# One-hot pass of a graph network: products with H between the groups of builds instead of behind a quarter's builds

## Chip, core and metric

One core of a Trainium2 chip runs the whole program. The metric is the device time of one execution in microseconds (us). The engines of the core work from queues of their own and wait for one another by semaphores: TensorE (PE in the rows, its weight loads PEld), VectorE (DVE), ScalarE (ACT), GpSimd (POOL), and SyncE (SP), which issues DMAs.

## The reference

Two message-passing layers over 12,500 nodes with 96 features and 400,000 edges, sorted by their target node `dst`. The change lies in the first sum over the edges, which is `msg_sum` and `deg` of the first layer:

```python
h = jnp.maximum(_layernorm(x, axis=-1), 0.0)
# layer 0
msg_sum = jax.ops.segment_sum(h[src], dst, num_segments=N)
deg = jax.ops.segment_sum(jnp.ones_like(src, dtype=h.dtype), dst, num_segments=N)
neigh_mean = msg_sum / jnp.maximum(deg, 1.0)[:, None]
y = neigh_mean @ Wl.T + bl + h @ Wr.T          # then batch norm, relu
x = x + relu(batch_norm(y))
# layer 1: twice  segment_max(x[src] @ W_msg + edge_attr @ W_edge, dst) + x @ W_root + b
```

## The kernel before

The program has stages: a layer norm and the tables of the one-hot pass, the one-hot pass (the sum above), the dense part of the first layer, and two max passes over the edges, in which GpSimd gathers rows.

**The one-hot pass** reads no row of h per edge. The nodes lie as H, 125 partitions by 100 tiles (node = 100 p + t); `Hs` holds for each tile 289 columns: h in three bf16 parts of 96 and a column of ones. The edges are cut into 3125 chunks of 128. A pair is a chunk and a target node that occurs in it; 128 pairs are a block, and there are `VB` = 123 blocks. For each pair a build makes the count matrix of its source nodes: a product of two one-hot matrices over the chunk's 128 edges, of the partition p (128 columns, the weights) and the tile t (100 columns). So a block has 128 builds (line 849), each 128x128 by 128x100, into `pairs_ps`. ScalarE copies them to `Abuf` in bf16 (line 686). Then 100 products with H (line 866), one for each tile, with 128 columns of `Abuf` as weights and the 289 columns of `Hs`, sum up into `sum_ps`: 128 pairs by 289.

**Tiling in a block.** A quarter (`s`, four of them, `NSUB`) is 32 pairs, for which VectorE makes both one-hots in two instructions (`one_hots`, line 1126), into two alternating buffers. A group (`g`, `PAIRV` = 8) is eight builds, for which `pairs_ps` has two halves of two PSUM banks each. Group n waits on `s_evac` until the copy of group n-2 is done, and ScalarE's copy waits on `s_pair` for the group. A quarter has 4 groups, a block 16, numbered n.

**Stages over blocks.** At step b (`adjacency` on TensorE) the builds are those of block b and the products those of block b-1, out of the other `Abuf`. Its first product waits until all 16 copies of block b-1 are done (`s_evac`) and `sum_ps` is read (`s_sum`). TensorE also transposes `srcm` of block b+1 (`transposed`, line 837), and merges the sums of block b-2 that belong to one node (`same_node`, `joined`, lines 858 and 859) into `total_ps`, which ScalarE copies (line 694) and GpSimd writes out (line 592). In `adjacency` of before, a quarter's four groups come first, after the second quarter the transpose, after the fourth the merge, and then the quarter's 25 products.

**VectorE at step b** (`sparse`) does one-hots of quarters 0 and 1, `members(b + 1)` (lines 1103 to 1060: which edges belong to the pair's node; makes `srcm` and `cidx`), one-hots 2, `block_sums(b - 2)` (lines 1136 to 1146: `same_node` and `joined` after the merge of the block before, the sum of the three parts into `psums`), one-hots 3, and `split(b + 1)` (lines 1113 to 1117, p and t out of the transposed `srcm`). The one-hots of quarter s wait on `s_pair` until the builds of quarter s-2 are done.

**ScalarE at step b** (`evacuate`) makes 16 copies, then `convert(b + 2)` (line 679), then the copy of the total.

What sets the order is the program text alone: every engine runs its queue in order. The steps 0 to 124 run by `blocks`: two steps by hand, 59 turns of a loop of two, five by hand.

Of the kernel before, what the change touches and what calls it, by code (L numbers as in the profile page):

```python
# [25 lines left out]
P = 128  # L26
EP = E // P
NP = 125
TILES = N // NP
# [14 lines left out]
VS = 32  # L44
NSUB = P // VS
HV = 3 * D + 1
SW = D + 1
PAIRV = 8
# [19 lines left out]
def gnn_kernel(nc, x, src, src_row, dst, ea_main, ea_tail, ea_last, wlT, bl, wrT, gamma, beta,  # L68
               w1_msg, w1_edge, w1_root, b1, w2_msg, w2_edge, w2_root, b2, out):
    ctx = ExitStack()  # L70
    with ctx:
# [3 lines left out]
        def sem(name):  # L75
            return ctx.enter_context(nc.semaphore(name))
# [28 lines left out]
        Hs = arena[0:NP, 0:HSW].bitcast(BF16).rearrange("p (t d) -> p t d", t=TILES)  # L105
        Abuf = [w.bitcast(BF16).rearrange("p (k v t) -> p k v t", k=TILES // 4, v=P)
                for w in (arena[0:NP, HSW:HSW + AW], XA[0:NP, 0:AW])]
# [110 lines left out]
        sum_ps = [bank[4 + k][:, 0:HV] for k in range(2)]  # L218
# [44 lines left out]
        s_evac = sem("s_evac")  # L263
        s_S = sem("s_S")
        s_nb = [sem(f"s_nb{k}") for k in range(2)]
        s_part = sem("s_part")
        s_sum = sem("s_sum")
# [23 lines left out]
        s_oh = sem("s_oh")  # L291
# [121 lines left out]
        def there(b, first=0, last=VB - 1):  # L413

            return not isinstance(b, int) or first <= b <= last

        def wait(eng, on, value):

            if not isinstance(value, int) or value > 0:
                eng.wait_ge(on, value)  # L420
# [379 lines left out]
        def _(pe):  # L800
# [32 lines left out]
            def transposed(b):  # L833
                if there(b):
                    pe.wait_ge(s_srcm, b + 1)
                    wait(pe, s_pt, b)
                    nc.tensor.transpose(turn_ps, srcm[:, :], ident[:, :]).then_inc(s_turn, 1)

            def adjacency(b, h, odd):
                for s in range(NSUB):  # L840
                    if there(b):
                        pe.wait_ge(s_oh, b * (2 * NSUB) + 2 * s + 2)
                        for g in range(VS // PAIRV):
                            n = s * (VS // PAIRV) + g
                            wait(pe, s_evac, b * (P // PAIRV) + (n - 1))
                            for v in range(PAIRV):
                                e = g * PAIRV + v
                                at = v * P
                                last = nc.tensor.matmul(pairs_ps[n % 2][:, at:at + TILES],  # L849
                                                        ohp[s % 2][:, e // 2, :, e % 2],  # L850
                                                        oht[s % 2][:, e // 2, :, e % 2], start=True, stop=True)
                            last.then_inc(s_pair, 1)
                    if s == 1:
                        transposed(b + 1)
                    if s == NSUB - 1 and there(b - 2):
                        pe.wait_ge(s_sum, b - 1)
                        wait(pe, s_tcopy, b - 2)
                        nc.tensor.matmul(total_ps, same_node[:, :], psums[:, :], start=True, stop=False)
                        nc.tensor.matmul(total_ps, joined[:, :], total[1 - odd][:, :], start=False, stop=True) \
                            .then_inc(s_total, 1)  # L860
                    if there(b - 1):
                        if s == 0:
                            wait(pe, s_evac, b * (P // PAIRV))
                            wait(pe, s_sum, b - 2)
                        for t in range(s * (TILES // NSUB), (s + 1) * (TILES // NSUB)):
                            last = nc.tensor.matmul(sum_ps[1 - odd], Abuf[1 - odd][:, t // 4, :, t % 4], Hs[:, t, :],  # L866
                                                    start=t == 0, stop=t == TILES - 1)
                        if s == NSUB - 1:
                            last.then_inc(s_S, 1)

            pe.wait_ge(s_foh, 2)
            for j in range(FJ):
                last = nc.tensor.matmul(HIST, first_oh[0][:, j, 0:VB], first_oh[1][:, j, :], start=j == 0,
                                        stop=j == FJ - 1)
# [7 lines left out]
            for n, of in enumerate((early[3], early[5], early[7])):  # L882
                last = nc.tensor.transpose(bank[2][:, n * P:n * P + VB], of, ident[0:VB, 0:VB])
            last.then_inc(s_tabT, 1)
            transposed(0)
            pe.wait_ge(s_low, LB)
            pe.wait_ge(s_one, 1)
            blocks(pe, adjacency)

            def own_term(k, g):  # L890
# [57 lines left out]
            for k in (1, 2):  # L948
# [5 lines left out]
                if k == 1:  # L954
                    pe.wait_ge(s_upto, 1)
                    nc.tensor.matmul(bank[6][0:NP, 0:1], below[0:NP, 0:NP], upto[:, TILES - 1:TILES],
                                     start=True, stop=True).then_inc(s_prefix, 1)
# [404 lines left out]
```

## Time and profile before

| | us |
|---|---|
| median of 3 runs | 11,367.55 (11,366.66 to 11,369.53) |
| the profiled execution | 11,369.08 |
| its span in the profile | 11,367.3 |
| one-hot pass in that span | about 137 to 3031 |

The rows have the start or the busy time of instructions with their line in the kernel, the engine, the operation, output<-inputs by buffer name, and shapes. `x25` is 25 instructions in one row. In square brackets stands the engine's idle time before the row, and what ended it.

### The profile page before, as it was taken

The page shows a single profiled execution, that of the slowest core. Times are in us where ns is not written, and L with a number is a line of the kernel's source. Part 1 is how long each engine was busy: PE and PEld are TensorE (multiplying, and loading weights), DVE is VectorE, ACT ScalarE, POOL GpSimd, SP SyncE. Part 2 cuts the span into 40 slices and gives each one's busy share as a digit, 9 for nine tenths or more (in the row PEclk, how much of TensorE's full clock was granted, in tenths as well). Part 3 has the DMA queues.
Part 4 walks back from the last instruction along what each step waited for, and adds up shares of the span by engine and source line. Part 5 has one row for each costly group of instructions (what it writes and reads, how often), then busy time and mean ns, then how long its engine had stood idle before and what let it go on. Part 6 is the DMA issues. An engine that isn't in the chain of part 4 may idle for free.

```text
span 11367.3 us, 171173 instructions
## 1 busy us (share of the span) xinstructions
PE 4558.2 (40%) x33427; PEld 3358.7 (30%) x33427; DVE 5379.4 (47%) x11325; ACT 1908.6 (17%) x3131; POOL 6464.4 (57%) x6728
## 2 busy tenths in 40 slices
PE   4888888888752222222222222322222212222221
PEld 3777777777531111111111111211111111111110
DVE  7777777777543333333333333233333333333333
ACT  4555555555430000000000000100000000000000
POOL 2111111111017777777777777677777777777776
PEclk9999999999866666655665665566666656556565
DMA  1000000000112333333333333233233333333332
GB/s 36 10 10 10 10 10 11 10 10 10 40 36 89 95 95 91 94 91 96 96 94 94 91 93 96 75 95 90 89 95 95 92 95 90 96 96 96 92 94 79
DMA packets 385907, 792.42 MB, mean 70 GB/s; under 512 B 191418, under 2 KB 208768, under 8 KB 352208
## 3 DMA queue, kind: packets, MB, share of 16 engines
q0 software_dynamic: 214208, 332.02, 12.0%
q10 hardware_dynamic: 54368, 310.44, 7.4%
q1 hardware_dynamic: 117290, 149.49, 4.3%
q8 instruction: 16, 0.26, 0.0%
q14 instruction: 25, 0.20, 0.0%
HBM read 464.95 MB, written 327.92 MB: 70 GB/s over the span
## 4 chain that ended last, share of the span: by engine, by line
PE 21%; POOL 20%; ACTq 19%; issue 18%; DVE 9%; DMA 7%; ACT 5%; SPq 1%; DVEq 1%; POOLq 0%
POOL lower L603 19%; ACTq L438 14%; PE psum L866 14%; DVE lower L1205 6%; ACTq L434 4%; PE psum L849 4%; DMA states<-lower 4%; ACT arena L686 2%; ACT XA L686 2%; DMA lower<-table,idx 2%; DVE lower L1197 2%; PE psum L822 1%; PE psum L816 1%; POOL lower L612 1%; SPq L438 1%
## 5 line engine op out<-in xcount | busy, mean ns | idle before, releaser
L603 POOL DMA_INDIRECT lower<-table,idx x6120 | 5792.9, 947 | 2230.2 <-issue 1882.5
L938 PE MATMUL psum<-We,lower 128*128 128x384 f32 x3124 | 1623.4, 691 | 4097.2 <-DVE lower L1197 4085.7
L1197 DVE TENSOR_TENSOR lower<-lower,psum 128x384 f32<-128x384 f32 x1564 | 748.9, 547 | 4722.2 <-DMA lower<-table,idx 4722.1
L938 PEld LDWEIGHTS psum<-We,lower 128*128 128x128 f32 x3124 | 847.1, 281 | 4848.6 <-DVE lower L1197 4230.0
L1205 DVE SCALAR_TENSOR_TENSOR lower<-lower,mask 128x96 f32<-128x96 f32 x5988 | 1924.9, 321 | 210.9
L592 POOL DMA_INDIRECT sums_dram<-total,sidx x123 | 124.5, 1012 | 2393.6 <-ACT total L694 2371.5
L1126 DVE TENSOR_TENSOR lower<-ramp_p,p_of 128x4096 bf16<-128x4096 bf16 x492 | 1127.9, 2293 | 567.5 <-PE psum L849 567.4
L849 PE MATMUL psum<-lower 128*128 128x100 bf16 x15744 | 977.8, 209 | 373.4 <-ACT arena L686 182.3
L849 PEld LDWEIGHTS psum<-lower 128*128 128x128 bf16 x15744 | 802.5, 97 | 539.8 <-ACT arena L686 256.0
L816 PE MATMUL psum<-ident,work 125*96 125x125 f32 x500 | 116.1, 377 | 1962.8 <-ACT work L724 922.3
L1126 DVE TENSOR_TENSOR lower<-ramp_t,t_of 128x3200 bf16<-128x3200 bf16 x492 | 898.3, 1826 | 0.0
L686 ACT CAST arena<-psum 125x800 bf16<-125x800 f32 x992 | 749.8, 830 | 675.8 <-PE psum L849 675.8
L686 ACT CAST XA<-psum 125x800 bf16<-125x800 f32 x976 | 737.3, 830 | 666.4 <-PE psum L849 666.3
L702 ACT ACTIVATE mask<-same 128x24 f32 (+1 forms) x262 | 44.3, 216 | 4674.7 <-DVE carry L1209 4618.5
L866 PE MATMUL psum<-arena 125*128 125x289 bf16 x6200 | 822.8, 288 | 0.0
L866 PE MATMUL psum<-arena,XA 125*128 125x289 bf16 x6100 | 807.9, 288 | 0.0
L866 PEld LDWEIGHTS psum<-arena 125*128 125x128 bf16 x6200 | 704.7, 115 | 64.9
L866 PEld LDWEIGHTS psum<-arena,XA 125*128 125x128 bf16 x6100 | 681.9, 113 | 72.9
L816 PEld LDWEIGHTS psum<-ident,work 125*96 125x96 f32 x500 | 71.0, 169 | 2036.3 <-ACT work L724 937.4
L724 ACT ACTIVATE work<-XA,shift,rstd 125x96 f32 (+1 forms) x200 | 75.1, 454 | 1364.8 <-DVE carry L1209 1358.6
L715 ACT COPY work<-arena 125x384 f32 x25 | 12.8, 511 | 1385.5 <-DVE carry L1209 1385.5
L612 POOL DMA_INDIRECT lower<-states,lidx x200 | 200.7, 1004 | 64.9 <-issue 58.2
(194 smaller groups left out, 2282.7 us busy)
## 6 DMA issues: line engine op xcount, KB each, us to landing
states<-lower ACTq DMA_DIRECT2D x260, 1152.0 KB, 4.4
lower<-table SPq DMA_DIRECT2D x8320, 0.4 KB
lower<-table ACTq DMA_DIRECT2D x8320, 0.4 KB
lower<-in_ea_main SPq DMA_DIRECT2D x260, 384.0 KB, 5.7
lower<-table,idx POOLq DMA_INDIRECT x6120
XA<-in_x SPq DMA_DIRECT2D x10, 840.0 KB
table<-arena SPq DMA_DIRECT2D x12, 672.0 KB
nodebc<-nodes_dram SPq DMA_DIRECT2D x123, 64.0 KB, 2.8
```

Of the source, the lines that this page charges most:

```text
L434: _, node = nc.values_load_multi_w_load_instructions(rowidx[0:1, at:at + RN], engines=[on], min_val=0, max_val=N - 1, skip_runtime_bounds_ ...
L438: eng.dma_start(gbuf[1][at + r:at + r + 1, ROWU, :], table[bass.ds(node[r], 1), :]) \
L603: pool.indirect_dma_start(out=gbuf[b][:, n, :], out_offset=None, in_=table[:, :], in_offset=bass.IndirectOffsetOnAxis(ap=idx[b][:, n:n + 1 ...
L612: pool.indirect_dma_start(out=slot(s)[:, t, :], out_offset=None, in_=states[:, :], in_offset=bass.IndirectOffsetOnAxis(ap=lidx[s][:, t:t + ...
L686: nc.scalar.copy(Abuf[odd][:, :, n * PAIRV:(n + 1) * PAIRV, :].rearrange("p k v t -> p v k t"), pairs_ps[n % 2][0:NP, :].rearrange("p (v c ...
L816: last = nc.tensor.transpose(bank[b][0:D, t * NP:(t + 1) * NP], tile(t), ident[0:NP, 0:NP])
L849: last = nc.tensor.matmul(pairs_ps[n % 2][:, at:at + TILES], ohp[s % 2][:, e // 2, :, e % 2], oht[s % 2][:, e // 2, :, e % 2], start=True, ...
L866: last = nc.tensor.matmul(sum_ps[1 - odd], Abuf[1 - odd][:, t // 4, :, t % 4], Hs[:, t, :], start=t == 0, stop=t == TILES - 1)
L938: nc.tensor.matmul(bank[q][:, 0:4 * D], ea_q[b][:, q, :], We[k][:, :], start=True, stop=True).then_inc(s_q[k], 1)
L1126: tt(to[s % 2], of[:, :].rearrange("p (w v) -> p w v", v=2).unsqueeze(1) .to_broadcast([P, VS // 2, w, 2]), values[odd][:, s * VS:(s + 1) ...
L1197: tt(rows, rows, bank[q][:, 0:n * D], ALU.add).then_inc(s_qadd[k], 1)
L1205: stt(out=row, in0=before, scalar=mask[b][:, n:n + 1], in1=row, op0=ALU.add, op1=ALU.max) \
```

## The change

In `adjacency` the products with H of step b now stand between the groups of builds: behind group n come the tiles from 100 n / 16 to 100 (n+1) / 16, six or seven of them, seven behind each fourth group. The transpose of `srcm` stands ahead of the third quarter, the merge behind the last products. The waits stay, one for one: the first product still waits on `s_evac` and `s_sum`, now behind the block's first group.

```diff
             def adjacency(b, h, odd):
                 for s in range(NSUB):
-                    if there(b):
-                        pe.wait_ge(s_oh, b * (2 * NSUB) + 2 * s + 2)
-                        for g in range(VS // PAIRV):
-                            n = s * (VS // PAIRV) + g
+                    if s == 2:
+                        transposed(b + 1)
+                    for g in range(VS // PAIRV):
+                        n = s * (VS // PAIRV) + g
+                        if there(b):
+                            if g == 0:
+                                pe.wait_ge(s_oh, b * (2 * NSUB) + 2 * s + 2)
                             wait(pe, s_evac, b * (P // PAIRV) + (n - 1))
...
                             last.then_inc(s_pair, 1)
-                    if s == 1:
-                        transposed(b + 1)
+                        if there(b - 1):
+                            if n == 0:
+                                wait(pe, s_evac, b * (P // PAIRV))
+                                wait(pe, s_sum, b - 2)
+                            for t in range(n * TILES // (P // PAIRV), (n + 1) * TILES // (P // PAIRV)):
+                                last = nc.tensor.matmul(sum_ps[1 - odd], Abuf[1 - odd][:, t // 4, :, t % 4],
+                                                        Hs[:, t, :], start=t == 0, stop=t == TILES - 1)
+                            if n == P // PAIRV - 1:
+                                last.then_inc(s_S, 1)
                     if s == NSUB - 1 and there(b - 2):
                         pe.wait_ge(s_sum, b - 1)
                         wait(pe, s_tcopy, b - 2)
...
-                    if there(b - 1):
-                        if s == 0:
-                            wait(pe, s_evac, b * (P // PAIRV))
-                            wait(pe, s_sum, b - 2)
-                        for t in range(s * (TILES // NSUB), (s + 1) * (TILES // NSUB)):
-                            last = nc.tensor.matmul(sum_ps[1 - odd], Abuf[1 - odd][:, t // 4, :, t % 4], Hs[:, t, :],
-                                                    start=t == 0, stop=t == TILES - 1)
-                        if s == NSUB - 1:
-                            last.then_inc(s_S, 1)
```

TensorE's queue in the loop of two steps, the first quarter of a block and the head of the second, before (the first eight builds of a group stand in two rows where the first one waits; `arena,XA` are the buffers of the products):

```order
L407 UNCONDITIONAL_BRANCH
L407 ISA
L420 ISA [waits s_oh]
L849 MATMUL psum<-lower 128x100 [waits s_evac]
L849 MATMUL psum<-lower 128x100 x7
...
L420 REGISTER_ALU
L849 MATMUL psum<-lower 128x100 [waits s_evac]
L849 MATMUL psum<-lower 128x100 x7
L866 MATMUL psum<-arena,XA 128x289 [waits s_sum,s_evac]
L866 MATMUL psum<-arena,XA 128x289 x24
L842 REGISTER_ALU
```

and in the changed kernel, the same place:

```order
L407 UNCONDITIONAL_BRANCH
L407 ISA
L420 ISA [waits s_oh]
L852 MATMUL psum<-lower 128x100 [waits s_evac]
L852 MATMUL psum<-lower 128x100 x7
L861 MATMUL psum<-arena,XA 128x289 [waits s_sum,s_evac]
L861 MATMUL psum<-arena,XA 128x289 x5
L852 MATMUL psum<-lower 128x100 [waits s_evac]
L852 MATMUL psum<-lower 128x100 x7
L861 MATMUL psum<-arena,XA 128x289 x6
```

The first product, with its wait for the copies of the block before, moved from behind four groups to behind one.

TensorE's queue at the end of a block, before:

```order
L849 MATMUL psum<-lower 128x100 [waits s_evac]
L849 MATMUL psum<-lower 128x100 x7
L856 REGISTER_ALU
L858 MATMUL psum<-psums,same_node 128x97 [waits s_tcopy,s_sum]
L859 MATMUL psum<-total,joined 128x97
L866 MATMUL psum<-arena,XA 128x289 x25
L842 ISA
L420 ISA [waits s_oh]
```

and in the changed kernel:

```order
L852 MATMUL psum<-lower 128x100 [waits s_evac]
L852 MATMUL psum<-lower 128x100 x7
L861 MATMUL psum<-arena,XA 128x289 x7
L866 REGISTER_ALU
L868 MATMUL psum<-psums,same_node 128x97 [waits s_tcopy,s_sum]
L869 MATMUL psum<-total,joined 128x97
L847 ISA
L420 ISA [waits s_oh]
```

The merge moved from ahead of the block's last products to behind them. The queues of the other four engines keep their order.

## Rows read from the trace of the kernel before

**Rows 1.** The page, the 40 slices: busy tenths of TensorE.

```profile
PE   4888888888752222222222222322222212222221
```

**Rows 2.** Timeline, TensorE, first and last products; start us, us, engine line operation.

```profile
156.93 4.42 PE L866 MATMUL psum<-arena 125*128 125x289 bf16 x25
...
3016.18 9.62 PE L866 MATMUL psum<-arena 125*128 125x289 bf16 x75
```

**Rows 3.** Timeline, TensorE, one block.

```profile
1500.06 0.29 PE L837 MATMUL psum<-ident,srcm 128*128 128x128 f32 x1
1500.19 3.31 PE L866 MATMUL psum<-arena,XA 125*128 125x289 bf16 x25
1503.34 0.90 PE L849 MATMUL psum<-lower 128*128 128x100 bf16 x16
1504.78 0.54 PE L849 MATMUL psum<-lower 128*128 128x100 bf16 x8 [0.55 <-ACT arena L686]
1505.51 0.54 PE L849 MATMUL psum<-lower 128*128 128x100 bf16 x8 [0.19 <-ACT arena L686]
1505.89 3.31 PE L866 MATMUL psum<-arena,XA 125*128 125x289 bf16 x25
...
1511.60 0.42 PE L858 MATMUL psum<-psums,same_node 128*128 128x97 f32 x2
...
1512.08 3.31 PE L866 MATMUL psum<-arena,XA 125*128 125x289 bf16 x25
...
1523.51 0.29 PE L837 MATMUL psum<-ident,srcm 128*128 128x128 f32 x1
```

**Rows 4.** Table of stretches: busy us of each engine, granted clock, DMA share, GB/s.

```profile
161.00:3016.00 2855.00, 2492.84 (x28366) 2193.51 (x28365) 2256.61 (x2541) 1524.92 (x2189) 401.38 (x359) 1.00 0.04 10
...
1500.06:1523.51 23.45, 20.48 (x238) 17.98 (x236) 18.61 (x21) 12.54 (x19) 3.34 (x3) 1.00 0.03 10
```

**Rows 5.** Waits from 161 to 3016 us: us in total, times, longest.

```profile
DVE lower L1126 <- PE psum L849: 567.4, 485, 2.2
PEld psum L849 <- ACT arena L686: 253.8, 488, 0.8
PEld psum L849 <- ACT XA L686: 253.2, 486, 0.8
```

**Rows 6.** Timeline, ScalarE, in the same block.

```profile
1503.90 3.02 ACT L686 CAST arena<-psum 125x800 bf16<-125x800 f32 x4 [2.81 <-PE psum L849]
...
1512.53 0.41 ACT L679 CAST sdf<-sdg 128x256 f32<-128x256 int32 x1
```

**Rows 7.** Groups by line, 161 to 3016 us: busy, mean ns, idle before.

```profile
L849 PE MATMUL psum<-lower 128*128 128x100 bf16 x15584 | 963.8, 208 | 362.2 <-ACT XA L686 181.1 <-ACT arena L686 181.1
...
L686 ACT CAST arena<-psum 125x800 bf16<-125x800 f32 x976 | 737.4, 830 | 665.4 <-PE psum L849 665.4
```

**Rows 8.** Timeline, VectorE, in the same block.

```profile
1500.26 2.29 DVE L1126 TENSOR_TENSOR lower<-ramp_p,p_of 128x4096 bf16<-128x4096 bf16 x1 [0.41 <-PE psum L849]
...
1504.21 0.28 DVE L1113 TENSOR_SCALAR rounded<-psum 128x128 f32<-128x128 f32 x1
...
1504.79 0.29 DVE L1117 SCALAR_TENSOR_TENSOR t_of<-p_of,psum 128x128 bf16<-128x128 bf16 x1
...
1515.78 0.27 DVE L1103 TENSOR_SCALAR member<-sdf,node_of 128x128 f32<-128x128 f32 x1
...
1516.30 0.15 DVE L1060 COPY cidx<-chunk_of 128x1 int32 x1
...
1521.94 0.28 DVE L1136 TENSOR_SCALAR same_node<-nodebc,node_of 128x128 f32<-128x128 f32 x1
...
1523.14 0.14 DVE L1146 COPY sidx<-put_at 128x1 int32 x1
```

**Rows 9.** Timeline, VectorE, at the start of the pass.

```profile
149.69 0.29 DVE L1117 SCALAR_TENSOR_TENSOR t_of<-p_of,psum 128x128 bf16<-128x128 bf16 x1
150.01 2.29 DVE L1126 TENSOR_TENSOR lower<-ramp_p,p_of 128x4096 bf16<-128x4096 bf16 x1
```

## The prediction

> **What bounds the kernel now.** I read the page first, to see which part of the 11,367.3 us span has TensorE at work: in nine of the first ten of its 40 slices TensorE is busy to eight tenths, and from the thirteenth on mostly to two [rows 1]. The edit touches only the first part, the one-hot pass. Its steady stretch begins with the first products with H at 156.93 us and ends where 75 products follow one another at 3016.18 us, when no builds are left [rows 2]. That is 2859.25 us. A period is the distance between two transposes of `srcm`, 1500.06 and 1523.51: 23.45 us for a block of 128 pairs [rows 3]. So the stretch holds 2859.25 / 23.45 = 121.9 periods; I take 122.
>
> Next, the table of stretches: from 161 to 3016 us TensorE is busy 2492.84 of 2855 us (87%), VectorE 2256.61 (79%), ScalarE 1524.92 (53%), at a granted clock of 1.00, the upper level [rows 4]. No engine is full, so a cycle of waits sets the pace. The waits of that stretch name it [rows 5]: VectorE waits for builds 567.4 us (485 times, so at each one-hot), and TensorE's weight loads wait for ScalarE's copies 253.8 + 253.2 = 507.0 us (974 times, twice a quarter). ScalarE's copies into one of the two `Abuf` alone wait 665.4 us for builds [rows 7].
>
> One quarter in order of time shows why [rows 3]. Sixteen builds (two groups of eight) start at 1503.34 and run without a gap, since both halves of `pairs_ps` are empty. The third group starts only at 1504.78, because ScalarE must first empty the half that it overwrites, the fourth at 1505.51. Then 25 products start at 1505.89. They last 3.15 us, as those from 1500.19 to 1503.34 do. In that time ScalarE finishes its copies and then has nothing to do: it idled 2.81 us before the one that starts at 1503.90 [rows 6]. TensorE and ScalarE take turns where they could overlap. The chain of waits would say the same; the start times say it with less work.
>
> **The change part by part.** It adds no TensorE operation and removes none: 128 builds, 100 products, one transpose and the two-part merge stay, only their order changes. The program order of the other four engines is the same, so no DMA issue, no `s_put`, no node load moves on its own queue.
>
> *The work itself.* Per block, by start times [rows 3]: eight builds 1505.51 to 1505.89 = 0.38 us, but this group restarts after a wait. Sixteen in a row are busy 0.90 us, and a last build ends about 0.21 us after its start (mean 208 ns [rows 7]), so the pitch is (0.90 - 0.21) / 15 = 0.046 us and a group is 0.37 us. Twenty-five products take 3.15 us, 0.126 each. The transpose takes 0.13 (1500.06 to 1500.19), the merge 0.48 (1511.60 to 1512.08). The sum without waits is 16 x 0.37 + 4 x 3.15 + 0.13 + 0.48 = 19.13 us, and with 0.38 it is 19.29. I take 19.2. Alternation might cost something at each switch, and the rows have both switches: products to builds at 1503.34 and builds to products at 1505.89 stand inside these times, without a gap. There are now 16 such pairs instead of 4, with 0.37 and 0.79 us (6.25 x 0.126) on each side.
>
> *What the moved products hide.* A group and its products take 0.37 + 0.79 = 1.16 us. Group n needs the copy of group n-2. That copy starts when group n-2 ends and takes 0.83 us (mean [rows 7]), about 0.9 with the handing over. Group n begins 2 x 1.16 - 0.37 = 1.95 us after the end of group n-2, so the copy is done 1.0 us early. ScalarE's 16 copies, conversion and total take 12.54 us of a block [rows 4], far below 19.2. The wait of the third and fourth group, 507.0 / 122 = 4.16 us a block by the rows of waits, goes to nothing; by the sum of the work it is 23.45 - 19.2 = 4.25 us.
>
> *What is late next at the start of a block.* The first six products of a block now stand behind one group instead of four, and they wait for all 16 copies of the block before. From the end of the last group to them TensorE has 7 products (0.88), the merge (0.48) and one group (0.37), 1.73 us; the last copy needs about 0.9. Slack is 0.8 us, so I cost this at nothing. If ScalarE were late by its conversion too (0.41 us [rows 6]), there would still be 0.4.
>
> *The merge, moved behind the last products.* It waits for VectorE's `psums`, which is ready before `sidx` ends at 1523.28, while the merge that reads it comes some 12 us later (as 1511.60 follows 1500.06 [rows 3, 8]). Behind it stands the next block's first group, which does not need it; ScalarE's copy of `total` (0.25 us) now falls at the block's border, where the first new group takes 0.37 us, so ScalarE's first copy starts perhaps 0.1 us late against 1.0 us of slack. Only at the very end does it show: VectorE makes `same_node` after the merge, and before this ran beside 25 products [rows 2]. This adds about 0.5 us once.
>
> *VectorE.* One-hots of quarter q+2 may be written when the builds of quarter q are done. These now end at 3 x 1.16 + 0.37 + 0.2 = 4.05 us of a quarter of 4.63 us, instead of about 2.75 (1503.34 to 1505.89 and 0.2) of 5.7. So VectorE gets its buffer back late. Its own work by start times: four pairs of one-hots at 3.95 us (1500.26 to 1504.21), `split` 0.87 (1504.21 to 1505.08), `members` 0.67 (1515.78 to 1516.45), `block_sums` 1.34 (1521.94 to 1523.28), together 18.7 us [rows 8]. Laid beside TensorE's 19.2 with quarters starting at 0, 4.63, 9.4 and 14.0, the one-hots of the third quarter run 4.05 to 8.0, `block_sums` to 9.3, those of the fourth to 13.3 (due at 14.0), `split` to 14.2, those of the next first quarter to 18.2 (due at 19.2), and the next second quarter's to 22.1 (due at 23.8). Nothing is late, but the margins are 0.7 to 1.7 us, and VectorE goes from 79% to 97% busy. I take TensorE as the bound.
>
> *The sum.* 122 x 4.25 = 518.5 us, from the profiled execution's 11,369.1 us: 10,850.6. The median of the runs shown, 11,367.6, lies 1.5 us below that execution; so 10,849. With 4.16 it is 10,860, with 4.32 it is 10,841. The stages after the pass start earlier and are otherwise untouched.
>
> **The rivals.**
>
> *TensorE's clock.* For the forecast: at 87% busy the clock stays at 1.00 for 2855 us [rows 4]. Against it: no long stretch shows TensorE at nearly 100%, which is what the change brings; the 75 products at the end of the pass take 9.62 us, 0.128 each with the tail of the last, as fast as in the quarters [rows 2], but that is short. The mechanism: the denser load makes the grant fall. Each tenth of clock costs 19.2 / 0.9 - 19.2 = 2.1 us a block. The gain is gone at 19.2 / 23.45 = 0.82; below that the kernel is slower. With a grant of 0.75 in the pass a block takes 25.6 us, and the time is 11,369 + 122 x 2.15 = 11,630. A mean of 1.00 over the stretch leaves the lower level no room in the kernel before.
>
> The Trainium skill ("TensorE: Matmul & The Clock Gate", the part on the clock gate) describes a peak-current limiter that holds a die at 13/16 of the full clock under dense matmuls, once three of its cores run them. By that figure a block would take an estimated 23.6 us and the change would bring nothing; this kernel runs on one core, and the trace shows no such grant in the pass, so this case has the 0.01 of the time left as it is.
>
> *VectorE becomes the bound.* The 18.7 us are 97% of TensorE's time. Seams between its pieces, hidden now by waits, would then show. The nearest row puts them near zero: at the start of the pass a one-hot starts at 150.01 when `t_of` ended at 149.98, a seam of 0.03 [rows 9]. From above, four seams of 0.41 us (the shortest wait before a one-hot [rows 8]) make 20.4 us. Then the gain is 122 x 3.05 = 372 us and the time 10,995. Half of that is 19.6 us a block, and 10,900.
>
> *The order does not change what TensorE does.* If the waits came from something other than the two halves of `pairs_ps`, they would stay, and the time would be about 11,367. Against it: the waits before the third and fourth group end with ScalarE's copies 974 times of 974 [rows 5], and the new order puts 0.79 us of work into each.
>
> **How the numbers follow.** My forecast, TensorE as the bound at 19.1 to 19.5 us a block, gets 0.78 and gives 10,837 to 10,886. VectorE as the bound (19.5 to 20.4) gets 0.15. The clock gets 0.05, of which 0.01 still faster, 0.01 level, 0.03 slower. No effect gets 0.02. About 0.2% (23 us) is what a measurement can tell: faster 0.94, same 0.03, slower 0.03. The predicted time is 10,849. The range takes 10,825 (19.0 us a block) below and 10,970 (20.2 us) above, which leaves out a slow VectorE and the clock.
>
> **What would show it.** In the changed profile: the distance between two transposes 19.1 to 19.5 us; TensorE's waits for ScalarE in the pass near 0 instead of 507; no idle of ScalarE above about 0.4 us; VectorE's waits for builds from 567 down to 60 or less; a grant of 1.00. If VectorE bounds, TensorE's loads wait for the one-hots at the head of a quarter, and a block is 19.6 us or more. If the start of a block stalls, the wait stands once per block, before the first product. The clock rival shows as a grant under 1.00 and products further apart than 0.126 us.

## The result, and the profile after

| | before | changed |
|---|---|---|
| median us | 11,367.1 (11,363.89 to 11,369.53, 4 runs) | 10,833.8 (10,828.5 to 10,838.31, 4 runs) |
| ratio | | 0.9529, 95% interval 0.9518 to 0.9541 |
| span in the profile | 11,367.3 | 10,826.8 |

The kernel is 533 us faster. The prediction was 10,849, with a range of 10,825 to 10,970.

The page's slices, busy tenths of TensorE, against [rows 1]: eight tenths have become nine (which stands for 90% and more), and the fall to two tenths comes one slice earlier, at the twelfth instead of the thirteenth (a slice is 271 us here and was 284).

```profile
PE   4999999996322222222222223322222222222220
```

The table of stretches (busy us of PE, PEld, DVE, ACT and POOL, granted clock, DMA share, GB/s), against [rows 4]:

```profile
161.00:2480.00 2319.00, 2319.00 (x28315) 2145.59 (x28312) 2232.73 (x2540) 1674.19 (x2185) 804.14 (x357) 1.00 0.04 12
```

TensorE is busy all of the 2319 us, at a granted clock of 1.00. VectorE is busy 96% of it, ScalarE 72%. The fifth engine, GpSimd, has gone from 401 to 804 us; the last section comes back to that.

The timeline of TensorE over one block, against [rows 3]:

```profile
1501.00 0.27 PE L837 MATMUL psum<-ident,srcm 128*128 128x128 f32 x1
1501.11 0.53 PE L852 MATMUL psum<-lower 128*128 128x100 bf16 x8
1501.48 0.93 PE L861 MATMUL psum<-arena 125*128 125x289 bf16 x6
1502.24 0.53 PE L852 MATMUL psum<-lower 128*128 128x100 bf16 x8
...
1510.40 0.36 PE L868 MATMUL psum<-psums,same_node 128*128 128x97 f32 x2
1510.59 0.39 PE L869 MATMUL psum<-total,joined 128*128 128x97 f32 x2
1510.82 0.53 PE L852 MATMUL psum<-lower 128*128 128x100 bf16 x8
1511.19 0.92 PE L861 MATMUL psum<-arena,XA 125*128 125x289 bf16 x6
...
1520.11 0.27 PE L837 MATMUL psum<-ident,srcm 128*128 128x128 f32 x1
```

No row has a wait in brackets. Eight builds take 0.37 us (1501.11 to 1501.48), six products 0.76 (1501.48 to 1502.24), and the merge 0.42 (1510.40 to 1510.82). From transpose to transpose it is 19.11 us here. Over all blocks between 300 and 2450 us the mean distance is 19.09 us, and in the kernel before it was 23.45. That is 4.36 a block, and 122 blocks make 532 us: the whole of the 533. The ends of the pass in the two profiles agree: the last merge ends at 3031.04 us before and at 2499.39 now, 531.7 us apart. Behind the pass the two executions differ by another 9 us (8336 and 8327), within the 8324 to 8339 of all the runs below.

The waits from 161 to 2480 us (us in total, times, longest), against [rows 5], are all that is left there of ScalarE's, VectorE's and TensorE's:

```profile
ACT arena L686 <- PE psum L852: 312.2, 972, 0.5
ACT XA L686 <- PE psum L852: 304.6, 913, 0.5
...
DVE lower L1127 <- PE psum L852: 44.2, 123, 1.0
ACT total L694 <- PE psum L869: 25.4, 120, 0.5
...
DVE lower L1127 <- DVE t_of L1118: 12.6, 58, 0.2
```

The two rows in which TensorE's loads waited for ScalarE (507 us) are gone. ScalarE now waits before nearly every copy (1885 times where it was 487), each time a little (0.5 us at most). Its timeline, against [rows 6]:

```profile
1501.68 0.83 ACT L686 CAST XA<-psum 125x800 bf16<-125x800 f32 x1 [0.53 <-PE psum L852]
1502.81 0.83 ACT L686 CAST XA<-psum 125x800 bf16<-125x800 f32 x1 [0.30 <-PE psum L852]
```

### The profile page after: what moved, and what is told of

The parts are those of the page before. It is cut to its first block, busy times and chain, and to the rows that moved or that the text cites. A ratio compares the mean times of both kernels' runs of the same rounds, so it can differ in the third digit from the quotient of the medians.

```text
span 10826.8 us, 171173 instructions
## 1 busy us (share of the span) xinstructions
PE 4382.5 (40%) x33427; PEld 3313.4 (31%) x33427; DVE 5348.1 (49%) x11325; ACT 2060.8 (19%) x3131; POOL 6856.5 (63%) x6728
## 4 chain that ended last, share of the span: by engine, by line
PE 24%; POOL 21%; ACTq 20%; issue 15%; DVE 10%; DMA 7%; ACT 1%; DVEq 1%; SPq 0%; POOLq 0%
POOL lower L603 21%; ACTq L438 15%; PE psum L861 14%; PE psum L852 7%; DVE lower L1206 6%; ACTq L434 5%; DMA states<-lower 4%; DMA lower<-table,idx 2%; DVE lower L1198 2%; PE psum L822 1%; PE psum L816 1%; POOL lower L612 1%; DMA lower<-states,lidx 0%; PE psum L911 0%; DMA arena<-in_dst 0%
## 5 line engine op out<-in xcount | busy, mean ns | idle before, releaser
L592 POOL DMA_INDIRECT sums_dram<-total,sidx x123 | 301.2, 2449 | 1460.6 <-ACT total L694 1446.3
L852 PE MATMUL psum<-lower 128*128 128x100 bf16 x15744 | 1051.7, 208 | 11.7 <-DVE lower L1127 8.9
L852 PEld LDWEIGHTS psum<-lower 128*128 128x128 bf16 x15744 | 936.5, 98 | 84.3 <-issue 5.5
L861 PE MATMUL psum<-arena 125*128 125x289 bf16 x6200 | 941.3, 288 | 0.0
L861 PE MATMUL psum<-arena,XA 125*128 125x289 bf16 x6100 | 928.1, 288 | 0.0
L686 ACT CAST arena<-psum 125x800 bf16<-125x800 f32 x992 | 820.0, 827 | 323.5 <-PE psum L852 323.2
L686 ACT CAST XA<-psum 125x800 bf16<-125x800 f32 x976 | 807.5, 827 | 310.5 <-PE psum L852 307.9
L861 PEld LDWEIGHTS psum<-arena 125*128 125x128 bf16 x6200 | 647.4, 115 | 47.0
L861 PEld LDWEIGHTS psum<-arena,XA 125*128 125x128 bf16 x6100 | 623.3, 113 | 56.3
L567 POOL DMA_INDIRECT sdg<-in_src,cidx x123 | 344.2, 2798 | 103.9 <-DVE cidx L1061 67.0
```

The costliest lines, as they stand in the source:

```text
L567: pool.indirect_dma_start(out=sdg[odd][:, n, :], out_offset=None, in_=of, in_offset=bass.IndirectOffsetOnAxis(ap=cidx[odd][:, :], axis=0)) \
L592: pool.indirect_dma_start(out=sums_dram[:, :], out_offset=bass.IndirectOffsetOnAxis(ap=sidx[odd][:, :], axis=0), in_=total[odd][:, :], in_ ...
L686: nc.scalar.copy(Abuf[odd][:, :, n * PAIRV:(n + 1) * PAIRV, :].rearrange("p k v t -> p v k t"), pairs_ps[n % 2][0:NP, :].rearrange("p (v c ...
L852: last = nc.tensor.matmul(pairs_ps[n % 2][:, at:at + TILES], ohp[s % 2][:, e // 2, :, e % 2], oht[s % 2][:, e // 2, :, e % 2], start=True, ...
```

## Experiments

Each ratio is to the kernel before, run beside it on the same chip. The changed kernel itself was run again only beside e9, e11 and e12, as e10; e1 to e4 and e5 to e8 ran on two other chips, so their times stand against 10,834 us only within several us (before took 11,359.9 us beside e1 to e4 and 11,368.6 beside e5 to e8), and the length of a block is the surer comparison. "A block" is the mean distance of two transposes of `srcm` between 300 and 2450 us.

**e1: products behind every second group.**

```diff
-                            if n == 0:
+                            if n == 1:
                                 wait(pe, s_evac, b * (P // PAIRV))
...
-                            for t in range(n * TILES // (P // PAIRV), (n + 1) * TILES // (P // PAIRV)):
+                            for t in range((n - 1) * TILES // (P // PAIRV) if n % 2 else 0, (n + 1) * TILES // (P // PAIRV) if n % 2 else 0):
```

> The changed kernel with 12 or 13 products behind every second group instead of 6 or 7 behind each. Theory A (the gain is ScalarE's copies hidden under products, no more): between group n and group n+2 there are still 1.57 us of products, more than the two copies need beyond the builds (0.83 + 0.73), so TensorE waits nowhere, 19.1 us a block, 10,834 us within 20. Rival B (only products between every two groups hide a copy): the second copy of each two is not covered and waits of about 0.3 us return in front of half the groups, 8 x 0.3 = 2.4 us a block, about 11,120 us.

Measured: 10,820.0 us (10,818.9 to 10,823.1), ratio 0.9525 (0.9509 to 0.9541), a block 19.04 us. TensorE waits nowhere between 200 and 2450 us. With two halves of `pairs_ps`, two groups may follow one another freely; it is the third in a row that waits. The finest interleaving is not needed.

**e2: two quarters of four in the old order.**

```diff
-                            for t in range(n * TILES // (P // PAIRV), (n + 1) * TILES // (P // PAIRV)):
+                            behind = (n, n + 1) if s % 2 == 0 else (n - 3, n + 1) if g == 3 else (0, 0)
+                            for t in range(behind[0] * TILES // (P // PAIRV), behind[1] * TILES // (P // PAIRV)):
```

> The changed kernel with quarters 1 and 3 in the order of before (four groups, then 25 products), quarters 0 and 2 interleaved. Theory A: half of the waits come back, 2 x 1.08 = 2.2 us a block, so 10,834 + 122 x 2.2 = 11,100 us, and TensorE's loads wait for ScalarE about 490 times instead of 974. Rival (the gain comes from the start of a block or the moved merge, which stay as changed here): 10,834 us.

Measured: 11,090.6 us, ratio 0.9763 (0.9747 to 0.9779), a block 21.23 us, 2.14 more than the changed kernel: 1.07 for each old quarter. Of its waits from 200 to 2450 us:

```profile
PEld psum L852 <- ACT arena L686: 110.3, 212, 0.7
PEld psum L852 <- ACT XA L686: 110.3, 212, 0.7
```

That is 424 waits in 106 blocks, four a block, where before had eight.

**e3: the merge back ahead of the last quarter's products.** The merge moves into the loop over groups, behind the builds of the 13th group and ahead of the last 25 products:

```diff
+                        if n == P // PAIRV - 4 and there(b - 2):
+                            pe.wait_ge(s_sum, b - 1)
+                            wait(pe, s_tcopy, b - 2)
+                            nc.tensor.matmul(total_ps, same_node[:, :], psums[:, :], start=True, stop=False)
...
-                    if s == NSUB - 1 and there(b - 2):
...
```

> The changed kernel with the merge of the sums back ahead of most of the last quarter's products (behind the 13th group). Theory A: the place of the merge carries nothing, 10,834 us within 15. Rival (the merge at the border of a block lets ScalarE's total and the next block's first group overlap, and is part of the gain): up to 0.5 us a block is lost, 10,895 us.

Measured: 10,833.3 us, ratio 0.9537 (0.9521 to 0.9552), a block 19.14 us. The merge's place carries none of the gain. The 0.05 us more of a block are the merge itself: its two parts take 0.26 + 0.22 = 0.48 us behind builds, where behind products they take 0.19 + 0.23 = 0.42.

**e4: the order of before, half copies.**

```diff
+                    KEEP = PAIRV if isinstance(b, int) else PAIRV // 2
...
-                            Abuf[odd][:, :, n * PAIRV:(n + 1) * PAIRV, :].rearrange("p k v t -> p v k t"),
-                            pairs_ps[n % 2][0:NP, :].rearrange("p (v c) -> p v c", v=PAIRV)[:, :, 0:TILES]
+                            Abuf[odd][:, :, n * PAIRV:n * PAIRV + KEEP, :].rearrange("p k v t -> p v k t"),
+                            pairs_ps[n % 2][0:NP, :].rearrange("p (v c) -> p v c", v=PAIRV)[:, 0:KEEP, 0:TILES]
```

> The kernel before with each of ScalarE's copies made half as large (4 of the 8 pairs of a group; the sums of the other pairs are not computed). Theory A: the waits of the third and fourth group are the length of ScalarE's copies. A copy falls from 0.83 to about 0.5 us; group 3 then waits about 0.35 us and group 4 almost nothing, 0.4 instead of 1.08 us a quarter, so 122 x 4 x 0.7 = 340 us less, 11,030 us (10,990 to 11,090). Rival (the wait is a hand-over that does not depend on the copy's length): 11,367 us.

Measured: 11,051.9 us, ratio 0.973 (0.9714 to 0.9746), 308 us less than before (340 expected), a block 20.78 us, 0.67 us less a quarter where 0.7 was expected. The copies of the five blocks that are built in the steps by hand are left whole (`KEEP`), which is part of the difference. A copy takes 0.5 us instead of 0.83, and the wait before the fourth group is gone (433 waits in 108 blocks, four a block).

**e5: the changed order, half copies.** The same edit on the changed kernel.

> The changed kernel with ScalarE's copies half as large, the same cut as in e4. Theory A (the copies lie under the products now): nothing, 10,834 us within 15, where the order of before gained 308 us from the same cut. Rival (some of the copy time still sets the pace): tens of us less.

Measured: 10,840.2 us, ratio 0.9535 (0.9521 to 0.955), a block 19.09 us. What is worth 308 us in the old order is worth nothing in the new one. With e4 this shows the mechanism from both sides: the copies were on the path and no longer are.

**e6 and e7: more work for VectorE,** behind the one-hots of the third quarter (e6) or of each quarter (e7, condition always true):

```diff
+                    if s == 2:
+                        wait(dve, s_extra, b)
+                        ts(extra[:, :], ramp[:, :], 1.0, None, ALU.mult).then_inc(s_extra, 1)
```

> The changed kernel with one VectorE instruction more per block (128x128 f32, to a buffer of its own, in the third quarter). It takes 0.28 us and about 0.05 for its wait. Theory A (TensorE is the bound, VectorE idles about 0.5 us a block): nothing or up to 10 us, 10,834 to 10,845. Rival (VectorE bounds already): 0.33 x 122 = 40 us more, 10,874 us.

> The changed kernel with that VectorE instruction in every quarter, 4 x 0.33 = 1.3 us a block. Theory A: VectorE's idle of about 0.5 us is used up and the rest shows, 0.8 x 122 = 98 us, 10,930 us. If VectorE had the 3 us to spare that ScalarE has, nothing: 10,834. If it bounds already: 10,995 us.

Measured: e6 10,838.4 us, ratio 0.9533 (0.952 to 0.9546), a block 19.09; e7 10,850.4 us, ratio 0.9545 (0.953 to 0.9559), a block 19.19. The expectation for e7 was 80 us too high because the dose was mis-sized. Its VectorE timeline:

```profile
1505.68 0.22 DVE L1135 TENSOR_SCALAR extra<-ramp 128x128 f32<-128x128 f32 x1
1505.81 0.28 DVE L1142 TENSOR_SCALAR same_node<-nodebc,node_of 128x128 f32<-128x128 f32 x1
```

The next instruction starts 0.13 us after it, not 0.33: a row's duration is not what an instruction adds to a queue, the distance to the next start is. Four of them add 0.54 us a block.

**e8: 92 of the 100 products.**

```diff
+            USED = TILES - 8
...
-                            for t in range(n * TILES // (P // PAIRV), (n + 1) * TILES // (P // PAIRV)):
+                            for t in range(n * USED // (P // PAIRV), (n + 1) * USED // (P // PAIRV)):
...
-                                                        Hs[:, t, :], start=t == 0, stop=t == TILES - 1)
+                                                        Hs[:, t, :], start=t == 0, stop=t == USED - 1)
```

> The changed kernel with 92 of the 100 products of a block (the last 8 tiles of H are left out of the sums). Theory A: TensorE's work falls by 8 x 0.126 = 1.0 us to 18.1 us a block, and VectorE takes over at about 18.6, so 0.5 x 122 = 61 us less, 10,773 us. Rival (VectorE is not near): 1.0 x 122 = 123 us less, 10,711 us.

Measured: 10,780.5 us, ratio 0.9484 (0.9469 to 0.9498), a block 18.65 us. TensorE has 1.0 us less to do and 0.44 comes out. The rest stands in two gaps, 0.38 us at the head of the last quarter (from 1509.69 six products take 0.76 us, to 1510.45) and 0.21 at the head of the next block, where the group starts 0.44 us after the merge's second part instead of 0.23:

```profile
1509.69 0.92 PE L863 MATMUL psum<-arena 125*128 125x289 bf16 x6
1510.83 0.54 PE L854 MATMUL psum<-lower 128*128 128x100 bf16 x8 [0.22 <-ACT XA L686]
...
1515.41 0.39 PE L871 MATMUL psum<-total,joined 128*128 128x97 f32 x2
1515.85 0.54 PE L854 MATMUL psum<-lower 128*128 128x100 bf16 x8
```

and VectorE's has this:

```profile
1506.68 2.28 DVE L1129 TENSOR_TENSOR lower<-ramp_p,p_of 128x4096 bf16<-128x4096 bf16 x1
1508.88 1.82 DVE L1129 TENSOR_TENSOR lower<-ramp_t,t_of 128x3200 bf16<-128x3200 bf16 x1
1510.61 0.28 DVE L1116 TENSOR_SCALAR rounded<-psum 128x128 f32<-128x128 f32 x1
```

The label blames ScalarE, but the builds of the new quarter also wait for one-hots that end at 1508.88 + 1.82 = 1510.70, just before 1510.83. VectorE itself waits for no build any more, in all of 200 to 2350 us. VectorE is the bound, at 18.65 us a block. Adding e7's 0.54 gives 19.19, what e7 measured, and in e7 VectorE waits for builds only once (0.2 us). So VectorE's own cycle is known from two sides: 18.65, against TensorE's 19.09.

**e9 and e10: the kernel of e1 and the changed kernel, side by side.**

> The kernel of e1 again, beside the changed kernel on the same chip. In e1 a block took 19.04 us against 19.09. If that is real, the time is 122 x 0.04 = 5 us below the changed kernel's; if e1's 14 us less than the changed kernel were the chip, nothing.

> The changed kernel, beside e9, e11 and e12 on the same chip: 10,834 us within 10.

Measured: e9 10,828.3 us (10,826.2 to 10,828.9, 5 runs), a block 19.04; e10 10,835.0 us (10,831.1 to 10,837.2, 5 runs), a block 19.09. The ratios to before are 0.9526 (0.9513 to 0.9539) and 0.9532 (0.9519 to 0.9545). The five times of one lie all below the five of the other, by 7 us at the median, and the shorter block accounts for 5 of them. Of e1's lead of 14 us only half is left side by side on one chip. So products behind every second group are the fastest order measured, by 0.06% over the changed one. That is too little for the ratios, whose intervals overlap; it rests on the five times and on the block, which is 19.04 us in both runs of the one and 19.09 in both of the other. Why a block is 0.04 us shorter was not looked into.

**e11: half of the one-hots of t.**

```diff
+                        k = VS // 2 if isinstance(b, int) or w == P else VS // 4
-                        tt(to[s % 2], of[:, :].rearrange("p (w v) -> p w v", v=2).unsqueeze(1)
+                        tt(to[s % 2][:, 0:k], of[:, :].rearrange("p (w v) -> p w v", v=2).unsqueeze(1)
...
```

> The changed kernel with only the first half of each one-hot of t made in the loop (VectorE's second instruction falls from 1.82 to about 1.0 us, four times a block; the builds of the other pairs read old values). Theory A (TensorE is the bound): VectorE has 3.3 us less to do and the time stays, 10,834 us within 15. Rival (VectorE sets the pace together with TensorE): tens of us less. And GpSimd's DMA instructions, 2.5 and 2.9 us long in the changed kernel where they were 1.0 and 1.4 before: if they wait for VectorE's one-hot instruction that runs when they begin, they get shorter with it, towards 1.7 us; if they are long because TensorE or ScalarE is busier, they stay.

Measured: 10,830.7 us, ratio 0.953 (0.9516 to 0.9545), a block 19.09 us. VectorE waits 428 us for builds instead of 41 (200 to 2450 us), and the time stays, 4 us below e10's on the same chip. TensorE is the only bound of the changed kernel. On GpSimd see the last section.

**e12: all 25 products between the second and the third group of a quarter.**

```diff
-                            if n == 0:
+                            if n == 1:
...
-                            for t in range(n * TILES // (P // PAIRV), (n + 1) * TILES // (P // PAIRV)):
+                            for t in range(s * (TILES // NSUB) if g == 1 else 0, (s + 1) * (TILES // NSUB) if g == 1 else 0):
...
-                            if n == P // PAIRV - 1:
+                            if n == P // PAIRV - 3:
```

> The changed kernel with all 25 products of a quarter between its second and its third group. Each two groups then have products on one side only, and four groups still follow one another without products, across the border of the quarters. Theory A (what counts is how many groups stand in a row): the waits are those of before, 1.08 us a quarter, 11,360 us within 30. Rival (what counts is that there is work between the second and the third group, where before the wait of 0.70 us stood): the larger wait goes, 122 x 4 x 0.7 = 340 us less, 11,025 us.

Measured: 11,293.1 us, ratio 0.9935 (0.992 to 0.995), a block 22.86 us. The rival is off by 268 us and falls. Theory A is off by 67, more than the 30 it allowed. What it missed is in TensorE's timeline:

```profile
1502.89 0.90 PE L852 MATMUL psum<-lower 128*128 128x100 bf16 x16
1503.63 0.42 PE L868 MATMUL psum<-psums,same_node 128*128 128x97 f32 x2
1503.88 0.39 PE L869 MATMUL psum<-total,joined 128*128 128x97 f32 x2
1504.34 0.54 PE L852 MATMUL psum<-lower 128*128 128x100 bf16 x8
...
1508.60 0.90 PE L852 MATMUL psum<-lower 128*128 128x100 bf16 x16
1510.05 0.54 PE L852 MATMUL psum<-lower 128*128 128x100 bf16 x8 [0.55 <-ACT arena L686]
```

The third group of a row starts 1.45 us after the first in both cases (1504.34, 1510.05). In the first case the merge fills the hole. Merge and transpose, 0.48 + 0.13 us, now stand in a hole once a block each, and 23.45 - 22.86 = 0.59. I had not counted them as cover. Any TensorE work in the hole hides as much of the copy as it is long, not the products alone.

## Why the prediction was right

**What bounded the kernel.** TensorE and ScalarE took turns over the two halves of `pairs_ps`. e4 and e5 show it by the copy's length, e2 by the number of old quarters, e12 by the number of groups in a row.

**The waits go away.** Forecast near 0 for 507; measured none.

**The work of a block.** The sum gave 19.13 us, from groups of 0.37; with groups of 0.38 it was 19.29, and I took 19.2. Measured is 19.09. A group is 0.37; 0.38 belongs to one that restarts after a wait. The merge is 0.42 and the transpose 0.11 (1501.00 to 1501.11), where they were 0.48 and 0.13. They now follow products, and before they followed builds; in e3 and e12, where the merge follows builds again, its first part is back at 0.26 and 0.25 us (1503.63 to 1503.88), against 0.19 in the changed kernel. Of the 0.11 us between 19.2 and 19.09, 0.07 were rounded upward and the rest is these two, less what the switches cost. They make 13 of the 15 us between 10,849 and 10,834. The rows of waits, 4.16 us a block, were low: by start times a quarter loses 1.07 us (1503.34 to 1505.89, less 4 x 0.37), 4.3 a block.

**A switch between builds and products costs next to nothing.** e1's and e9's order has eight turns of builds and products a block, the changed kernel 16, and its block is 0.04 us longer (e10 against e9), if that is the switches. The order of before has four; the sum over its rows, with the merge at 0.42 and the transpose at 0.11, is 19.05 us, and 0.04 remain to 19.09.

**The start of a block.** The first products behind one group, the wait for all 16 copies: no wait there. In the block shown the last copy ends at 1510.54 and the product starts at 1511.19, a slack of 0.65 us where 0.8 was forecast.

**The merge behind the last products** costs nothing in the loop (e3). At the very end of the pass 0.5 us were forecast once. The last merge of the pass waited 0.99 us for VectorE's sums in the kernel before and waits 1.38 now, 0.4 more:

```profile
3030.36 0.46 PE L858 MATMUL psum<-psums,same_node 128*128 128x97 f32 x2 [0.99 <-DVE psums L1144]
...
2498.70 0.46 PE L868 MATMUL psum<-psums,same_node 128*128 128x97 f32 x2 [1.38 <-DVE psums L1145]
```

**VectorE.** Forecast 18.7 us of work and small margins, with TensorE as the bound; measured 18.65 by e8, with 0.44 to spare. In the block shown the one-hots are ready 0.86 to 1.58 us before their builds, where 0.7 to 1.7 was forecast. Its waits for builds were to fall to 60 or less: 44 us. That the 18.7 came out so well is in part luck, for two small errors cancel. The seam behind `split` was put at 0.03 us by [rows 9]. In the changed kernel it is 0.13 us in one block and 0.21 in the next (1505.70 to 1505.91 here); the row of waits for its own `t_of`, 12.6 us, holds only the longer ones. And `members` and `block_sums` were counted to the end of their last row, though the next instruction starts before that: `block_sums` adds 1.26 us (1518.73 to 1519.99), not 1.34.

```profile
1505.41 0.29 DVE L1118 SCALAR_TENSOR_TENSOR t_of<-p_of,psum 128x128 bf16<-128x128 bf16 x1
1505.91 2.29 DVE L1127 TENSOR_TENSOR lower<-ramp_p,p_of 128x4096 bf16<-128x4096 bf16 x1 [0.22 <-DVE t_of L1118]
...
1518.73 0.28 DVE L1137 TENSOR_SCALAR same_node<-nodebc,node_of 128x128 f32<-128x128 f32 x1
...
1519.93 0.15 DVE L1147 COPY sidx<-put_at 128x1 int32 x1
1519.99 2.29 DVE L1127 TENSOR_TENSOR lower<-ramp_p,p_of 128x4096 bf16<-128x4096 bf16 x1
```

The rival "VectorE becomes the bound" falls by e11 but was close: it would bind with 0.5 us more work a block (e7) or 0.5 us less on TensorE (e8).

**ScalarE's idle** was to stay under about 0.4 us; behind seven products it is 0.42, and behind a transpose as well 0.53. A detail without a cost.

**The clock.** With TensorE busy all of 2319 us the grant stays at 1.00, the upper level, so the clock rival falls. The Trainium skill ("TensorE: Matmul & The Clock Gate", Part 1, on the clock gate) has its peak-current limiter start only with a third busy core of a die. This trace, on one core, agrees as far as it goes; a program on three cores was not tried.

**No effect** falls with the result.

## What to carry to other kernels

Where one engine fills a ring of buffers and another empties it, count how many fills stand in a row in the filler's queue. When there are more than the ring has buffers, each further one waits for what is left of an emptying, even if neither engine is full: here 0.70 us before the third fill and 0.36 before the fourth, with fills of 0.37 us and copies of 0.83. Other work of the same engine between the fills hides this for nothing. In this kernel any work did, for as long as it lasted (0.48 us of merge in e12), and once in every ring length was enough where it was as long as the emptyings that it had to cover (1.5 us of products behind every second fill in e1). Before expecting the whole wait back, lay out the next engine's own cycle by distances from start to start; here it lay 0.44 us behind, and 2% of a block are all that is left before it binds.

## What I had not expected of the hardware

GpSimd does the same three DMA instructions a block, but they took 2.49, 2.87 and 1.41 us instead of 1.01, 1.38 and 0.96. Before, with VectorE beside it:

```profile
1514.00 1.01 POOL L592 DMA_INDIRECT sums_dram<-total,sidx  x1 [19.49 <-ACT total L694]
1514.01 1.85 DVE L1126 TENSOR_TENSOR lower<-ramp_t,t_of 128x3200 bf16<-128x3200 bf16 x1
1515.32 1.39 POOL L567 DMA_INDIRECT sdg<-in_src,cidx  x1 [0.30 <-issue]
...
1517.01 0.95 POOL L567 DMA_INDIRECT sdg<-in_dst,cidx  x1 [0.30 <-issue]
```

In the changed kernel:

```profile
1512.06 1.82 DVE L1127 TENSOR_TENSOR lower<-ramp_t,t_of 128x3200 bf16<-128x3200 bf16 x1
1512.19 2.57 POOL L592 DMA_INDIRECT sums_dram<-total,sidx  x1 [11.66 <-ACT total L694]
...
1514.78 2.29 DVE L1127 TENSOR_TENSOR lower<-ramp_p,p_of 128x4096 bf16<-128x4096 bf16 x1 [0.32 <-PE psum L852]
1515.07 2.85 POOL L567 DMA_INDIRECT sdg<-in_src,cidx  x1 [0.30 <-issue]
```

Each takes what is left of the one-hot instruction that runs when it begins, and 0.8 to 0.95 us more: 1513.88 - 1512.19 = 1.69, and 2.57; 1517.07 - 1515.07 = 2.00, and 2.85; 1515.86 - 1515.32 = 0.54, and 1.39. The one that meets an idle VectorE takes 0.95. Only the instruction that is already running counts: the DMA instruction of 1515.07 ends at 1517.92, while the next one-hot has been running since 1516.99. Between 200 and 2350 us of the changed kernel all 337 of these DMA instructions begin under a one-hot, and 336 follow the rule; the other begins 0.03 us behind the start of a one-hot and takes 1.01 us. In e11, where VectorE idles more:

```profile
1512.08 1.61 POOL L592 DMA_INDIRECT sums_dram<-total,sidx  x1 [13.39 <-ACT total L694]
1513.99 0.97 POOL L567 DMA_INDIRECT sdg<-in_src,cidx  x1 [0.30 <-issue]
1515.26 2.52 POOL L567 DMA_INDIRECT sdg<-in_dst,cidx  x1 [0.30 <-issue]
```

The first met a one-hot with 0.73 us left (1511.82 + 0.99), the second a gap, the third one that began at 1514.67 and had 1.70 left. For e11 I had expected all of them to get shorter. They did not; the length of each goes by what it meets, with TensorE and ScalarE as busy as before. In e3, which differs from the changed kernel in the merge's place alone, the instruction of line 592 takes 1.03 us in the mean, for it meets the last 0.14 us of a one-hot. The Trainium skill ("SBUF — State Buffer", "SBUF: two separate sides") says that a VectorE instruction with two inputs in SBUF and a GpSimd instruction that reads SBUF exclude each other over a shared pair of ports, and that the one that starts first keeps it for its whole length. These rows fit that, with one-hots that compare two inputs and DMA instructions that take their indices from a buffer there; that the reading of the indices is what waits was not isolated. The longer instructions cost nothing here: GpSimd still waits for ScalarE's total (11.66 us in the row above), and of the waits from 161 to 2480 us none is for GpSimd. In a kernel whose gathers are on the path, filling VectorE's gaps may lengthen them; that was not tried.
